# Expert stage of a language-model tower: a router quotient placed ahead of split shares, and the last pair's rows turned and routed three chunks earlier

**Profiler page.** How to read it: one execution, slowest core, us unless ns; L and a number is a source line. 1 busy time by engine, 2 the same in 40 slices (tenths; PEclk the granted TensorE clock), 3 DMA queues, 4 the chain that set the end, 5 groups by cost and what they waited for, 6 DMA issues and landing times.

```text
span 240.0 us, 7236 instructions
## 1 busy us (share of the span) xinstructions
PE 203.5 (85%) x2772; PEld 131.9 (55%) x2772; DVE 180.0 (75%) x417; ACT 164.5 (69%) x307; POOL 147.7 (62%) x204
## 2 busy tenths in 40 slices
PE   7977788887898997876788889885998986999993
PEld 3643446445565665654565566542656754666672
DVE  4224665969985689979975779487798999279996
ACT  2378867178696677977488988866785686278760
POOL 6730000168787757683588856585798979257772
PEclk9999999999999999999799999997999999799999
DMA  1577300000000000000000000000000010001010
GB/s 38 121 168 175 76 19 3 0 4 3 3 0 3 3 3 3 5 0 3 0 3 0 3 0 3 3 3 1 3 0 3 0 25 1 3 0 26 0 25 22
DMA packets 8396, 4.50 MB, mean 19 GB/s; under 512 B 7556, under 2 KB 7852, under 8 KB 8364
## 3 DMA queue, kind: packets, MB, share of 16 engines
q1 hardware_dynamic: 8364, 4.06, 7.2%
HBM read 3.53 MB, written 0.52 MB: 17 GB/s over the span
## 4 chain that ended last, share of the span: by engine, by line
PE 40%; DVE 29%; ACT 12%; issue 8%; SPq 6%; POOL 2%; DMA 1%; DVEq 0%; ACTq 0%; POOLq 0%
PE bank L1505 36%; DVE shared L1451 4%; ACT early L710 2%; DVE nmx L1215 2%; ACT qT L901 2%; PE bank L1764 2%; ACT oT L695 2%; DVE oT L1241 1%; DMA w1s<-in_w1r_dram 1%; DVE L L1418 1%; ACT oTx L701 1%; DVE shared L1055 1%; DVE qst L1370 1%; SPq L244 1%; DVE sqr L1248 1%
## 5 line engine op out<-in xcount | busy, mean ns | idle before, releaser
L1505 PE MATMUL bank<-early 64*64 64x256 f32 (+7 forms) x556 | 54.7, 353 | 11.6 <-DVE early L948 3.1
L442 POOL TENSOR_TENSOR shared<-shared 128x512 f16<-128x512 f32 (+1 forms) x45 | 51.5, 1145 | 18.8 <-ACT shared L878 15.3
L1505 PEld LDWEIGHTS bank<-early 64*64 64x64 f32 (+4 forms) x556 | 30.2, 126 | 30.8 <-issue 6.4
L1451 DVE SCALAR_TENSOR_TENSOR shared<-bank,qT 128x512 f32<-128x512 f32 x44 | 30.2, 688 | 10.3 <-ACT qT L901 5.5
L901 ACT ACTIVATE qT<-bank 128x512 f32<-128x512 f32 x44 | 26.2, 596 | 13.6 <-PE bank L1505 13.6
L364 POOL TENSOR_TENSOR stat<-stat,neghalf 128x4 f32<-128x4 f32 x8 | 8.1, 1018 | 37.3 <-DVE stat L1033 34.1
L878 ACT CAST shared<-shared 128x512 f16<-128x512 f32 x44 | 27.0, 614 | 4.0 <-DVE shared L1451 3.8
L1505 PE MATMUL bank<-onehot,w1h 128*128 128x512 f16 x88 | 27.0, 389 | 2.7 <-ACT qT L901 2.7
L1505 PE MATMUL bank<-onehot,w3h 128*128 128x512 f16 x88 | 27.1, 391 | 1.1 <-DVE shared L1451 0.8
L511 POOL TENSOR_TENSOR oTx<-oT,oTx 128x512 f16<-128x512 f32 x16 | 19.0, 1187 | 9.8 <-ACT oTx L701 9.7
L1505 PE MATMUL bank<-w2xh,shared 128*128 128x128 f16 (+1 forms) x240 | 23.3, 214 | 1.9 <-POOL shared L442 1.5
(11 more groups left out here) (234 smaller groups left out, 457.1 us busy)
## 6 DMA issues: line engine op xcount, KB each, us to landing
early<-in_tcn_w_dram SPq DMA_DIRECT2D x2, 320.0 KB, 4.1
w1s<-in_w1m_dram SPq DMA_DIRECT2D x2, 256.0 KB, 3.5
qT<-in_w3m_dram SPq DMA_DIRECT2D x2, 256.0 KB, 3.6
out_dram<-L SPq DMA_DIRECT2D x8, 64.0 KB, 1.7
qw<-in_attn_q_dram SPq DMA_DIRECT2D x4, 64.0 KB, 2.5
hTs<-in_w2m_dram SPq DMA_DIRECT2D x1, 256.0 KB
cos<-in_cos_t_dram SPq DMA_DIRECT2D x2, 96.0 KB, 2.3
sin<-in_sin_t_dram SPq DMA_DIRECT2D x2, 96.0 KB, 2.1
```

The source lines that it names most:

```text
L442: nc.gpsimd.tensor_tensor(hhx[:, i, 1, c], hh[:, u % RING, c], hhx[:, i, 0, c], ALU.subtract).then_inc(S["lo_ready"], 1)
L1451: V_.scalar_tensor_tensor(hh[:, u % RING, :], bank[B_BANK[u % 2]][:, :], HH_SCALE / FFN_SCALE, sil[:, u % 2, :], ALU.mult, ALU.mult).then_ ...
L1505: return nc.tensor.matmul(out_, l_, r_, start=a, stop=z, skip_group_check=skip)
```

**Old kernel.**

| what | value |
| --- | --- |
| median of 3 runs | 240.91 us (240.69 to 240.97) |
| the profiled execution's own time | 241.75 us |
| its span in the trace | 240.0 us |
| mean granted TensorE clock | 0.978 |
| PE busy | 203.5 us (85%) |
| DVE busy | 180.0 us (75%) |
| ACT busy | 164.5 us (69%) |
| POOL busy | 147.7 us (62%) |
| chain that ended last | PE 40%, DVE 29%, ACT 12%, issue 8% |

**Task.**

```python
NE, TOPK, C = 8, 2, 64
HID = int(8 / 3 * C)                      # 170
x = x + y @ wo.T                          # y: attention values, each divided by its softmax sum
flat = _rmsnorm(x, ln2_w).reshape(-1, C)  # 2048 rows
probs = jax.nn.softmax(flat @ router_w.T, axis=-1)
tp, ti = jax.lax.top_k(probs, TOPK)
tp = tp / (jnp.sum(tp, axis=-1, keepdims=True) + 1e-09)
weights = jnp.sum(tp[..., None] * jax.nn.one_hot(ti, NE, dtype=flat.dtype), axis=1)
out = jnp.zeros_like(flat)
for e in range(NE):
    hh = jax.nn.silu(flat @ w1[e].T) * (flat @ w3[e].T)
    out = out + weights[:, e:e + 1] * (hh @ w2[e].T)
return x + out.reshape(8, 256, C)
```

**Modification.** On VectorE the router quotient of the first two pairs moves from behind the product of chunk 2 to behind that of chunk 1, ahead of the last batch's shares, with two waits of its own, since its scratch lies in bank 7. The last shares are split: one half behind chunk 2, one behind chunk 3. ScalarE's three squares on that quotient move from chunk 3 to chunk 4. For the last pair, the rows are turned in chunk 21 instead of 24, copied in 22 instead of 25, routed in 23 instead of 26 and taken in behind chunk 23 instead of 27. Its tanh moves from 28 to 26, its quotient from 30 to 31, its squares from 32 to 33.

```diff
@@ scalar @@
-                if u == 3:
+                if u == 4:
                     router_squares(0)
 ...
-                if u == 25:
+                if u == 22:
                     f_rows(3, SUM_BANK)
-                if u == 28:
+                if u == 26:
                     router_tanh(2)
-                if u == 32:
+                if u == 33:
                     router_squares(2)
@@ vector @@
-            def shares(b):
+            def shares(b, halves=(0, 1)):
 ...
-                for half, b_ in enumerate((2, 7)):
-                    heads = slice(2 * half, 2 * half + 2)
+                for half in halves:
+                    b_, heads = (2, 7)[half], slice(2 * half, 2 * half + 2)
 ...
             def eighth_root(i):
                 dve.wait_ge(S["tanh_ready"], i + 1)
+                if i == 0:
+                    dve.wait_ge(S["wo_ps"], B)
+                    dve.wait_ge(S["yT_ready"], B)
 ...
                 if u == 2:
-                    shares(B - 1)
+                    shares(B - 1, (0,))
+                if u == 3:
+                    shares(B - 1, (1,))
 ...
-                if u == 2:
+                if u == 1:
                     eighth_root(0)
 ...
-                if u == 27:
+                if u == 23:
                     router_in(3)
-                if u == 30:
+                if u == 31:
                     eighth_root(2)
@@ tensor @@
-                if u == 24:
+                if u == 21:
                     f_transposed(3, SUM_BANK)
-                if u == 26:
+                if u == 23:
                     routed(3, SUM_BANK)
```

**Outcome.** The edit saved 2.5% of the run time.

| | before | after |
| --- | --- | --- |
| median | 240.94 us (4 runs, 240.69 to 241.87) | 235.0 us (4 runs, 234.24 to 235.63) |
| ratio, 95% interval | | 0.9745 (0.9702 to 0.9789) |
| profiled execution's own time, its span | 241.75 us, 240.0 us | 235.46 us, 233.5 us |
| mean granted clock | 0.978 | 0.991 |

The kernel became faster by 5.9 us in the medians; the forecast was 234.7 us.

The account below looks back on a forecast made before the run. The expert loop was taken as a close rotation of four engines that stands still twice, at chunks 3 and 27. Terms 3.0 + 3.6 - 0.4 = 6.2 us gave 234.7 us, between 232.6 and 237.6.

Parts of the forecast that it names:

- The first halt: Chunk 3: quotient behind chunk 1 frees ScalarE's SiLU; first down projection about 2.9 us earlier, 3.0 us in all.
- The second halt: Chunk 27: logits read behind chunk 23 let TensorE's sum go on without slow clock; a gain of 3.6 us.
- The give-back: Chunk 21: turning waits for pair 0's result, TensorE idles about 1.4 us, mostly hidden; 0.4 us taken off.
- The way to the other side: Chunk 21: new halt drops the clock lastingly, eating both gains; about 241.6 us; chance of slower 0.04.

**Why the prediction was right, and where its sizes were off.**

The main cause of the measured outcome is that two halts are gone, in each of which TensorE and then the other engines waited for a small late piece of a router, and with them the half clock (1.2 GHz) behind them. From the first product of the expert loop to the last (VectorE makes one product to a chunk) the traces show 74.52 us before and 67.42 us after. The change has two parts: the quotient, shares and squares of the first two pairs, and the seven moves of the last pair. With the first part alone, chunks 0 to 13 took 3.61 us less; with the last pair's moves alone, chunks 21 to 43 took 3.48 us less. These make up the 7.10 us, and the medians agree (3.02 and 3.06 us for the parts, 5.9 us for both). The whole loops of these two traces don't add up so (5.16 and 2.71 us), because behind the halt that was left the clock didn't fall in the one, and cost 0.77 us more than before in the other. Of the 7.10 us, about 2.5 are the clock: with both waits left in place and idle TensorE given matmuls that nobody reads, the clock stayed up and the loop took 72.03 us.

The first halt. The forecast said that ScalarE's squares, waiting 2.33 us for a quotient that stood behind the shares, held a SiLU and so TensorE for 2.68 us, that the first down projection would come about 2.9 us earlier, that other engines would absorb most of the slow clock, and that the part was worth 3.0 us. The down projection came 3.06 us earlier. But by chunk 6 the halt was worth 2.12 us and the clock 0.87: from the first product to that of chunk 6 it took 11.04 us before, 10.17 us before with the idle time filled with matmuls, and 8.05 us after. So part of the halt's 3.06 us was made up by chunk 6 and little of the slow clock, and that the sum of both came to 3.0 us there is luck.

The whole part was worth 3.62 us, and the missing 0.6 us is one VectorE instruction farther on, the square of the last pair's rows: 1.17 us before, 0.55 us after. In these rows of the kernels before and after it stands with the GpSimd product that was running when it began.

```profile
178.29 1.17 DVE L1248 TENSOR_TENSOR sqr<-idx 128x256 f32<-128x256 f32 x1
```
```profile
178.03 1.16 POOL L442 TENSOR_TENSOR shared<-shared 128x512 f16<-128x512 f32 x1
```
```profile
175.89 0.55 DVE L1248 TENSOR_TENSOR sqr<-idx 128x256 f32<-128x256 f32 x1
```
```profile
175.00 1.16 POOL L442 TENSOR_TENSOR shared<-shared 128x512 f16<-128x512 f32 x1
```

Both times the VectorE instruction ends about 0.27 us after the GpSimd one (179.46 and 179.19; 176.44 and 176.16): it began earlier in the GpSimd instruction before, and so stood longer. All eight traces have it so: it took 1.16 or 1.17 us in the three kernels where ScalarE's squares stand in chunk 3 and 0.55 to 0.60 us in the other five, and ended 0.27 to 0.29 us after the GpSimd one in each. The Trainium skill, page "SBUF — State Buffer", section "SBUF: two separate sides", says that the port pair shared by these two engines is held for a whole instruction while the other blocks, where VectorE's instruction has two inputs in SBUF and GpSimd's reads SBUF; these rows agree.

Which half of the first part did it: with the squares alone moved a chunk on, 2.74 of the 3.62 us are there; the quotient ahead of the shares adds 0.88 us; with the shares left whole behind chunk 2 the loop takes 67.44 us instead of 67.42, so the split is worth nothing. The forecast credited only the quotient's place for what the squares' place mostly gave. By the medians the squares alone (237.61 us) are even faster than the whole first part (238.67 us); that isn't explained, and the split of 2.74 and 0.88 us rests on the traces.

The second halt. The forecast put the gain at 3.6 us, by the product that began at 208.55 after VectorE had idled 4.06 us. That product came 3.71 us nearer to the one ahead of it, and one chunk on it was 4.29 us; the term was taken one chunk too early. Of the 4.29 us, 1.63 are the clock and 2.66 the halt: with the halt there and the clock up, these two chunks took 6.26 or 6.27 us in three traces, against 7.90 us before and 3.61 us after. In two of the three (the first part alone, with a halt of 2.49 us, and the squares alone) the clock stayed at 1.00 with nothing done for it: so how much of the 1.63 us an execution pays varies, and the 7.10 us hold for the two executions that were traced.

The give-back. The forecast had TensorE idle 1.4 us ahead of the turning in chunk 21, instead of 0.65 us, took most of the delay for hidden behind a VectorE that was busy 9.26 of 10 us, and took off 0.4 us. TensorE idled 1.50 us, and chunks 21 to 27 lost 0.82 us. This is the step that had the mechanism wrong: nothing was hidden. From the turning on, TensorE was busy for all of 13.55 us, past the product of chunk 29, while VectorE was busy for 11.59 of them, so TensorE and not VectorE paced the stretch, and its added idle time (1.50 less 0.65, that is 0.85 us) was paid in full. With the turning one chunk later TensorE idled 0.65 us again and chunks 21 to 29 took 0.84 us less (15.96 us before, 12.49 after, 11.65 with the later turning). Up to chunk 27, VectorE's products show it as two waits (0.48 us) and the taking in of the logits, which now stands there (0.33 us); the latter is still in the kernel with the later turning, so it is no part of the 0.84 us that came back.

The way to the other side, a new slow clock behind the halt in chunk 21, didn't come: the granted clock was 1.00 from 192 to 208 us.

So the terms were 3.0 + 3.6 - 0.4 = 6.2 us, and the trace has 3.62 + 4.29 - 0.82, which is the 7.10 us up to rounding. The misses of the three terms go both ways and partly cancel. The spans of the two traces differ by 6.5 us, because the profiled execution after entered the expert loop 0.61 us later than the one before; over eight traces the entry varied from 157.75 to 159.08 us. The medians differ by 5.9 us, and what the executions without a trace did isn't shown. The closeness of 234.7 to 235.0 us owes something to this scatter.

**What to carry to other kernels.**

When engines with programs in fixed order pass work round, look for the small piece whose input comes late and which stands ahead of something that all wait for; moving it one turn of the loop back can be worth more than making its input earlier, and here one moved line gave 2.74 of the 3.62 us of the first part in the traces. Count a long idle of TensorE with the slow matmuls behind it, but as a price that some executions pay and others don't. And when a move adds a wait on an engine, look how that engine will stand once the halts are gone: it was idle at times before, but afterwards TensorE had no gap for 13.55 us, and the whole 0.85 us of added idle time was paid. The busy share of another engine in the trace before (9.26 of 10 us) was no measure of that.

**What the runs showed of the hardware.**

The clock's fall behind a halt is not a function of the halt's length alone. At chunk 27, an idle of 2.41 us was followed by 1.2 GHz in the kernel before (0.50 from 205.8 to 209.2 us), while idles of 2.49 us (first part alone) and 2.42 us (squares alone) at the same place were followed by a clock of 1.00. At the first halt, idles of 2.68 and 2.69 us (kernel before, and last pair's moves alone) were both followed by the half clock, but it began 0.55 us behind the end of the halt in the one and 2.4 us behind it in the other, and its cost differed by 0.77 us. What the engine did ahead of the halts at chunk 27 was the same chunks of the same work, in 22.32 to 22.40 us from the product of chunk 13 to that of chunk 27. The Trainium skill, page "TensorE: Matmul & The Clock Gate", Part 1, says that the monitor which sets the clock watches a window that runs free of the kernel, so that the same kernel meets it at another phase from run to run; that is in keeping with these rows, which can't show the phase itself. The same page says that in the kernels measured for it the clock's ratio took two values only; the one-microsecond stretches here have 0.50 and 1.00, with values between them only where a change falls inside.

With 58 small matmuls in otherwise idle time the clock was 1.00 behind both halts, at no cost that the trace shows (the first down projection came 8.16 us after the first product, before 8.15), and the loop was 2.5 us shorter in the traced execution. The mean granted clock was 0.991 to 0.995 in its four executions, against 0.970 to 0.984 in seven of the kernel before.
